# Graph attention in two layers: merge scaling by ScalarE's copies, sums over heads by TensorE, moved copies

### What is the reference?

```python
# x: 4096 x 64 f32; adj: 4096 x 4096 int32 (here 0 or 1)
h = relu(layernorm(x))                       # layer 1: one head
Wh = h @ W
e = leaky_relu((Wh @ a_src)[:, None] + (Wh @ a_dst)[None, :], 0.2)
x = x + elu(softmax(where(adj > 0, e, -9e15), axis=1) @ Wh)
h = relu(layernorm(x))                       # layer 2: 8 heads, classes by adj
Q, K, V = (h @ w + b for w, b in ((Qw, Qb), (Kw, Kb), (Vw, Vb)))
S1 = einsum('id,kdh->ikh', Q, a[:, :512, :])
S2 = einsum('jd,kdh->jkh', K, a[:, 512:, :])
k = clip(adj, 0, 7)
e = leaky_relu(S1[i, k[i, j]] + S2[j, k[i, j]], 0.2)   # 4096 x 4096 x 8, 0 where adj < 0
out = einsum('ijh,jhd->ihd', softmax(e, axis=1), V.reshape(4096, 8, 64))
x = x + out.reshape(4096, 512) @ Pw + Pb
```

### What was edited?

On ScalarE, the copy of each group of new sums from PSUM becomes eight copies that scale by the factor of their head, and the old sums O are scaled by four copies per head, one head per tile; VectorE adds the two, one group of two heads at a time, and GpSimd's merge goes. The projections of g=0 stand at tiles 2, 3, 6, 8, 10, 12 of g=1 and those of g=1 at tiles 2, 3, 12, 15, 18, 21 of g=2, the weights' sums first. In the tail TensorE adds old and new sums over the heads by matmuls with the identity. Several copies and small steps of layer 1 and of g=0 move.

```diff
-    MERGE = 14
+    MERGE = 8
+    TURNS = (2, 5, 0, 1, 3, 4)
+    FIRST_TURNS, LATER_TURNS = (2, 3, 6, 8, 10, 12), (2, 3, 12, 15, 18, 21)
+    OLD_P = 5
...
-                    link.mark(nc.gpsimd.tensor_tensor(O[:, b], O[:, b], fa, ALU.mult))
-                    link(nc.gpsimd.tensor_tensor(accT[:, b], accT[:, b], fb, ALU.mult))
-                    link(nc.gpsimd.tensor_tensor(O[:, b], O[:, b], accT[:, b], ALU.add))
...
-            SQUARES_AT = {(0, 5): 0, (1, 1): 1, (1, 3): 2, (2, 0): 3}
+            SQUARES_AT = {(0, 4): 0, (1, 1): 1, (1, 2): 2, (2, 1): 3}
...
+                        if p > 1:
+                            pair_hT(p - 2)
+                    if p == 0 and g == 0:
+                        weights_qk()
+                    if p == 0 and g == 1:
+                        weights_v()
...
-                    if p == 0 and g == 2:
-                        weights_qk()
                     if p == 0 and g == 3:
-                        weights_v()
-                    if p == 0 and g == 4:
                         weights_s()
...
+                    act.wait_ge(ab_done, g)
+                    act.wait_ge(merged, (g - 1) * 4)
+                    for i in range(IB):
+                        for e in range(2):
+                            w = nc.scalar.activation(accT[:, i, h + e, :], src[:, i, e, :], ACT.Copy,
+                                                     scale=ab[:, 1, i * H + h + e:i * H + h + e + 1])
+                    w.then_inc(accT_done, 1)
+
+                def old_sums(g, h):
+
+                    act.wait_ge(ab_done, g)
+                    act.wait_ge(accT_done, 6)
+                    act.wait_ge(merged, (g - 1) * 4)
+                    for i in range(IB):
+                        w = nc.scalar.activation(O[:, i, h, :], O[:, i, h, :], ACT.Copy,
+                                                 scale=ab[:, 0, i * H + h:i * H + h + 1])
+                    w.then_inc(old_scaled, 1)
...
-                    if jt in (4, 5, 8, 9):
-                        t_out({4: 4, 5: 5, 8: 6, 9: 7}[jt])
                     if jt == 4:
                         pair_elu(NP - 1)
-                    if jt == 7:
+                    if jt in (5, 6, 10, 11):
+                        t_out({5: 4, 6: 5, 10: 6, 11: 7}[jt])
+                    if jt == 8:
                         pair_hT(NP - 1)
...
-                        if g > 0 and 4 <= at < 10:
-                            transposed(g - 1, at - 4, at - 4)
                         if g > 1 and at == MERGE + 2:
                             factors(g - 1)
+                        if g > 1 and MERGE + 3 <= at < MERGE + 3 + H:
+                            old_sums(g - 1, at - MERGE - 3)
+                        turns = FIRST_TURNS if g == 1 else LATER_TURNS
+                        if g > 0 and at - 3 in turns:
+                            transposed(g - 1, TURNS[turns.index(at - 3)], turns.index(at - 3))
...
+                ADDS_AT = {(at + 4) * H + 4: m for m, at in enumerate(LATER_TURNS[2:])}
+
+                def add_sums(g, m):
+
+                    dve.wait_ge(accT_done, g * 6 + m + 3)
+                    dve.wait_ge(old_scaled, (g - 1) * H + 2 * m + 2)
+                    both = slice(2 * m, 2 * m + 2)
+                    nc.vector.tensor_tensor(O[:, :, both, :], O[:, :, both, :], accT[:, :, both, :], ALU.add)\
+                        .then_inc(merged, 1)
...
-                FINISH_AT, LN_AT = {24: 0, 25: 1, 26: 2, 27: 3, 28: 4, 30: 5}, 37
+                FINISH_AT, LN_AT = {24: 0, 25: 1, 26: 2, 27: 3, 28: 4, 30: 5}, 41
...
-                    if p in (32, 36):
+                    if p in (32, 40):
...
-                    if p == 80:
+                    if p == 92:
                         dve.wait_ge(t_sb, NI)
...
-                link.mark(nc.vector.tensor_tensor(O[:, :, 0:4, :], O[:, :, 0:4, :], accT[:, :, 0:4, :], ALU.add))
-                dve.wait_ge(old_s, IB * 4)
-                link(nc.vector.tensor_tensor(O[:, :, 4:H, :], O[:, :, 4:H, :], accT[:, :, 4:H, :], ALU.add))
-                link(nc.vector.tensor_reduce(res[:, :, :], O[:, :, :, :].rearrange("p b h f -> p b f h"), AX.X, ALU.add))
-                nc.vector.tensor_tensor(res[:, :, :], res[:, :, :], x1[:, :, :], ALU.add).then_inc(fstep, 1)
+                dve.wait_ge(total_ps, 1)
+                nc.vector.tensor_tensor(res[:, :, :], ps[:, 0, 0:IB * F].rearrange("p (b f) -> p b f", f=F), x1[:, :, :],
+                                        ALU.add).then_inc(fstep, 1)
...
                         weights(1).then_inc(den_done, 1)
-                        values(0).then_inc(pe_quad, 1)
+                        values(0, 0, 2)
...
+                        values(0, 2, 4).then_inc(pe_quad, 1)
                         values(1).then_inc(pe_quad, 1)
...
+                def total(a, h, first=False, last=False):
+
+                    return nc.tensor.matmul(ps[:, 0, 0:IB * F], identF[:, :], a[:, :, h, :], start=first, stop=last)
+
+                for m in range(2):
+                    pe.wait_ge(new_s, m + 1)
+                    for h in (2 * m, 2 * m + 1):
+                        total(accT, h, first=(h == 0))
+                pe.wait_ge(old_p, 1)
+                for h in range(OLD_P):
+                    total(O, h)
+                pe.wait_ge(new_s, 3)
+                for h in (4, 5):
+                    total(accT, h)
+                for h in range(OLD_P, H):
+                    pe.wait_ge(old_s, (h - OLD_P + 1) * IB)
+                    total(O, h)
+                pe.wait_ge(new_s, 4)
+                total(accT, 6)
+                total(accT, 7, last=True).then_inc(total_ps, 1)
```

More of the change, by code:

```diff
@@ L204, in graph_attention_share @@
         ld_w0, ld_w1, ld_pb, consts = sem("ld_w0"), sem("ld_w1"), sem("ld_pb"), sem("consts")
-        vstep, gstep, fstep = sem("vstep"), sem("gstep"), sem("fstep")
+        vstep, fstep, old_scaled = sem("vstep"), sem("fstep"), sem("old_scaled")
         pool_id, ident = sem("pool_id"), sem("ident")
@@ L237, in graph_attention_share @@
         fab_made, old_p, old_s = sem("fab_made"), sem("old_p"), sem("old_s")
-        scaled = sem("scaled")
+        scaled, new_s, total_ps = sem("scaled"), sem("new_s"), sem("total_ps")
         den_done, den_tr, den_got, proj_ps = sem("den_done"), sem("den_tr"), sem("den_got"), sem("proj_ps")
@@ L356, in _ @@
                                     pattern=[[-1, P]], channel_multiplier=1).then_inc(ident, 1)
-            link = Chain(pool, gstep)
             def program(kvals):
                 segs = segments(kvals)
-                base = link.n
-                def merge(b):
-                    fa, fb = (ab[:, m, b * H:(b + 1) * H].unsqueeze(2).to_broadcast([P, H, F]) for m in range(2))
-                    link.mark(nc.gpsimd.tensor_tensor(O[:, b], O[:, b], fa, ALU.mult))
-                    link(nc.gpsimd.tensor_tensor(accT[:, b], accT[:, b], fb, ALU.mult))
-                    link(nc.gpsimd.tensor_tensor(O[:, b], O[:, b], accT[:, b], ALU.add))
[L372 to L376, removed]
+                pool.wait_ge(merged, 4 * (len(segs) - 2))
                 pool.wait_ge(fab_made, 1)
                 nc.gpsimd.tensor_tensor(
[L380 to L383, removed]
+                    O[:, :, 0:OLD_P, :], O[:, :, 0:OLD_P, :],
+                    fab[:, 0, :].rearrange("p (b h) -> p b h", h=H)[:, :, 0:OLD_P].unsqueeze(3)
+                    .to_broadcast([P, IB, OLD_P, F]), ALU.mult).then_inc(old_p, 1)
             both_paths(pool, program)
@@ L567, in _ @@
                         sums_out(p - 1)
+                        if p > 1:
[4 more added lines that the diff above has]
+                        weights_v()
                     if p == 0 and g < 4:
                         values0(2 * G8 + 4 * g, 2 * G8 + 4 * g + 4)
-                    if p == 0 and g == 6:
+                    if p == 0 and g == 5:
                         h_means()
@@ L664, in transposed @@
                     act.wait_ge(acc_tr, g * 6 + turn + 1)
-                    if g >= 2 and turn == 0:
-                        act.wait_ge(merged, g - 1)
-                        act.wait_ge(scaled, g)
                     tr = ps[:, 6 + turn % 2, :].rearrange("p (b c) -> p b c", b=IB)
                     Q = b // 3
[L670 to L676, removed]
@@ L677, in transposed @@
-                    nc.scalar.activation(dst, src, ACT.Copy).then_inc(accT_done, 1)
+                    if b % 3 == 2:
+                        if g >= 2:
+                            act.wait_ge(scaled, g)
+                        nc.scalar.activation(
+                            (den if g == 0 else denT)[:, :].rearrange("p (b h) -> p b h", h=H)[:, :, 4 * Q:4 * Q + 4],
+                            tr.rearrange("p b (h r) -> p b h r", r=32)[:, :, :, 0], ACT.Copy).then_inc(accT_done, 1)
+                        return
@@ new lines, in transposed @@
+                    h = 4 * Q + 2 * (b % 3)
+                    src = tr.rearrange("p b (h f) -> p b h f", f=F)
```

(82 more changed lines are left out.)

12 lines of the change are left out of this document (4 added, 8 removed).

### What did one profiled run look like?

The page is one execution under the profiler, slowest core; times in us unless marked ns, Lnnn a source line. Parts: engine busy times, 40 slices in busy tenths (PEclk is TensorE's granted clock), DMA queues, the critical chain, the costliest instruction groups (busy, mean ns, idle before and its releaser), DMA issues.

```text
span 656.7 us, 9533 instructions; the slowest of 8 cores (653.2 to 656.7 us)
## 1 busy us (share of the span) xinstructions
PE 597.7 (91%) x3542; PEld 199.0 (30%) x3542; DVE 579.4 (88%) x862; ACT 423.4 (64%) x893; POOL 22.5 (3%) x19
## 2 busy tenths in 40 slices
PE   5568999987999969979998999999999999799994
PEld 4223433223332412422222233332233322132222
DVE  6893797897699797969989999999988999999987
ACT  4785969779387654934567866774965664466613
POOL 0000000000000000000000000000000008300001
PEclk9797899997999999998999999999999999999998
DMA  8999789999999732100000300000000000000000
GB/s 252 305 333 292 258 264 338 309 344 345 307 346 346 283 129 81 48 1 0 1 1 0 129 1 1 1 1 0 1 1 1 1 2 0 1 1 1 1 1 12
DMA packets 11765, 77.84 MB, mean 119 GB/s; under 512 B 2137, under 2 KB 2169, under 8 KB 3138
## 3 DMA queue, kind: packets, MB, share of 16 engines
q1 hardware_dynamic: 11714, 77.18, 35.1%
HBM read 76.88 MB, written 0.29 MB: 118 GB/s over the span
## 4 chain that ended last, share of the span: by engine, by line
PE 57%; DVE 16%; DMA 12%; ACT 7%; issue 6%; SPq 1%; DVEq 0%; ACTq 0%
PE ps L1492 31%; PE ps L1499 16%; DMA raw<-in_adj 12%; DVE T L864 6%; DVE T L995 4%; ACT pos L400 3%; PE ps L1299 2%; PE ps L1309 2%; PE ps L1535 2%; DVE T0s L995 2%; ACT bt L493 1%; PE ps L1356 1%; ACT R L624 1%; PE ps L1377 1%; DVE res L1164 1%
## 5 line engine op out<-in xcount | busy, mean ns | idle before, releaser
L995 DVE SCALAR_TENSOR_TENSOR T<-R,th,M 128x512 f32<-128x512 f32 x336 | 233.8, 765 | 3.4 <-PE ps L1499 3.4
L864 DVE SCALAR_TENSOR_TENSOR T<-r,th,pos 128x1024 f32<-128x1024 f32 x128 | 159.0, 1278 | 38.8 <-PE ps L1309 25.1
L1492 PE MATMUL ps<-T,Ws 128*64 128x512 f32 x672 | 152.8, 598 | 5.3 <-DVE T L995 5.2
L400 ACT ACTIVATE pos<-raw 128x2048 bf16<-128x2048 int32 x64 | 120.6, 1906 | 51.9 <-DVE T L864 34.6
L648 ACT ACTIVATE Ws<-h,bt 128x64 f32<-128x64 f32 x512 | 129.4, 335 | 22.1 <-PE ps L1492 11.5
L1299 PE MATMUL ps<-T,wh 128*64 128x512 f32 x512 | 124.4, 618 | 6.0 <-DVE T L864 5.9
L995 DVE SCALAR_TENSOR_TENSOR T0s<-R,th,M 128x512 f32<-128x512 f32 x176 | 119.9, 744 | 2.5 <-PE ps L1499 2.0
L1499 PE MATMUL ps<-T,bt 128*32 128x512 f32 x672 | 81.8, 604 | 5.8 <-DVE T L995 5.8
L1492 PE MATMUL ps<-T0s,Ws 128*64 128x512 f32 x352 | 80.8, 597 | 1.4 <-DVE T0s L995 1.2
L638 ACT ACTIVATE M<-Mt,onesF 128x512 bf16<-128x512 bf16 x64 | 46.2, 722 | 51.9 <-DVE T L995 34.2
L1492 PEld LDWEIGHTS ps<-T,Ws 128*64 128x64 f32 x672 | 45.8, 136 | 104.6 <-issue 100.8
(11 more groups left out here) (217 smaller groups left out, 310.4 us busy)
## 6 DMA issues: line engine op xcount, KB each, us to landing
raw<-in_adj SPq DMA_DIRECT2D x64, 1024.0 KB, 16.8
R<-row_scores SPq DMA_DIRECT2D x3, 2048.0 KB, 8.8
r<-layer_row_scores SPq DMA_DIRECT2D x3, 512.0 KB, 20.0
xs<-in_x SPq DMA_DIRECT2D x2, 512.0 KB, 5.4
A0s<-in_qkv SPq DMA_DIRECT2D x1, 390.0 KB
bt<-in_a SPq DMA_DIRECT2D x1, 256.0 KB
row_scores<-sT SPq DMA_DIRECT2D x1, 144.0 KB
bt<-in_Pw SPq DMA_DIRECT2D x1, 128.0 KB
```

What stands on the lines that cost most here:

```text
L400: nc.scalar.activation(pos[:, u // 2 % PN, :, u % 2 * CH:(u % 2 + 1) * CH], raw[:, u % RS, :, :], ACT.Relu)\
L864: nc.vector.scalar_tensor_tensor(out=T0[:, num % TS, :], in0=r0[:, p % 2, :], scalar=th0[:, jt:jt + 1], in1=pos[:, (p * NG1 + jt // UJ) % ...
L995: p = nc.vector.scalar_tensor_tensor(out=T[u][:, h, :], in0=R[g % 2][:, h, :], scalar=th[:, jt, S * H + h:S * H + h + 1], in1=M[:, u, :], ...
L1492: last = nc.tensor.matmul(ps[p0:p0 + F, 3 * Q + hh // 2, :], Ws[:, u, h, :], T[u][:, h, :], start=(jt == j0), stop=(jt == j1 - 1))
```

### How long did it take before?

| | us |
|---|---|
| median of 3 runs (lowest, highest) | 661.56 (657.98, 663.54) |
| profiled execution, its own time | 658.59 |
| its span on the slowest core | 656.7 |
| PE busy | 597.7 (91%) |
| DVE busy | 579.4 (88%) |
| ACT busy | 423.4 (64%) |
| POOL busy | 22.5 (3%) |
| one tile of layer 2, DVE: 8 operations from 541.20 | 5.38 |
| 16 ScalarE copies of 128x64 in the tail (L747) | 3.93 |
| one VectorE addition of 128x1024 in the tail (L1161) | 1.22 |
| TensorE's idle time before 52.31 (released by ScalarE's copies of the weights, L462) | 9.01 |

### What did the forecast say?

It took adjacency transfers to pace layer 1 and TensorE, otherwise without a gap, to lose time in the later stretches. It wrote 661.6 - 4 - 4 - 2 + 0.5 = 651.5, then said 653.5 us, range 646.5 to 660.5.

### What happened to the run time?

Faster: a run takes 4.2% less time than it did.

The kernel after takes 634.23 us (median of 4 runs, 633.06 to 634.65) against 662.55 us for the kernel before on the same chip: a ratio of 0.9581, 95% interval 0.953 to 0.9632. It is faster by 4.2%, outside the stated range. The profiled execution took 634.54 us.

What follows compares the result with a forecast made beforehand.

Steps and rivals of the forecast that it cites:

- the four places where time would move: Merge in the last segment, start of the second layer, first layer, tail: 4, 4 and 2 us gained, 0.5 lost.
- Layer 1: First layer, at the adjacency transfers' pace: earlier copies of the weights should give back about 2 us.
- The first segment of layer 2: Start of the second layer: ELU ahead of score copies on ScalarE, later on VectorE, maxima later; 4 us gained.
- The merge: Last segment: removing twelve GpSimd operations returns about 4 us; VectorE's four 128x512 additions in exchange should mostly hide.
- The tail: After the last scaling: VectorE's 7.1 us go, TensorE's sums queue behind projections, about 7.4 plus 0.4; perhaps 0.5 us lost.
- The strongest way to the other side: Last segment: ScalarE's scaled copies deliver late, four 2.5 us stalls; early weights wait delays casts: 665 us; slower-by-over-1% chance 0.08.
- The deduction for gains that meet the next limit: Whole kernel: part of the returned time usually meets the next limit, so 653.5 us was forecast instead of 651.5.

### Why was the prediction wrong?

The direction was right and so were the four places where time would move, but the forecast of 653.5 us (646.5 to 660.5) missed 634.2. The sizes of the terms failed, layer 1 above all, and a deduction on top of the sum made it worse. (The terms of the sum, 661.6 - 4 - 4 - 2 + 0.5, also give 652.1 and not 651.5.)

**Layer 1 is the main cause: 13.0 us, priced at 2.** With all of its moves and nothing else, the kernel took 648.7 us against 661.7. The step of the prediction that failed was to read one wait of TensorE (9 us, for ScalarE's copies of the weights) and to take half of ScalarE's later idle time for data, 4.5 us, as its price. That idle time was not the price: at the same cast 3.3 us of it are still there in the kernel after. Two things were missed.

First, the price of the wait stood elsewhere, in the transfers. While TensorE waited, VectorE could fill no buffer and ScalarE's casts released no space for adjacency data, and from 66 to 92 us the transfers were busy for only 71% of the time; 29% of 26 us is 7.5 us that a stage at the transfers' pace doesn't get back. That is the slowest core, where the wait was 9.0 us; the other seven waited 5.4 to 7.9 us and were at 83 to 90%. With these copies alone moved the share rose to 0.99 or more on every core and the kernel took 655.3 us, 6.4 less by the medians and 3.2 to 7.0 by the ratio's interval.

Second, there was a second wait of the same kind that the prediction never looked at: TensorE waited 4.4 us, until 159.4 us, for one ScalarE copy of 0.6 us, of the transposed h, queued behind three casts and a square. The granted clock was on average 0.68 over 154 to 170 us; in the kernel with the weights' copies moved, where the wait of 4.0 us ended at 152.8 us, it was 0.50 until 165 us, the lower of its two levels, 1.2 GHz, and a group of eight matmuls took 3.68 us instead of 1.94. VectorE then had work for 5.5 us of 16, and casts piled up: the data were in at about 222 us, the last cast began at 229.4. With this copy and its like in the next pair moved as well the kernel took 649.7 us, another 5.6 less, the clock stayed at 1.00 behind the former wait, and the last cast began at 223.7 with the data in no earlier. The Trainium skill ("TensorE: Matmul & The Clock Gate", part 1) says that the array's clock has these two levels and that recent idleness brings the lower; the trace agrees with 0.50.

The other moves of layer 1 are worth 1.0 us in all. They took away most of a third wait (4.5 us, 0.5 with them, for a copy of the early maximum on VectorE), and the way from the last cast to the first table of layer 2 fell to 20.2 us from 22.0 before and from 22.3 to 23.2 with only the two kinds of copies moved; the next segment gave most of that back, as told below. Which of them did it was not run apart. The kernel after still has a wait of this kind, 4.3 us between 60 and 120 us, for a ScalarE copy out of PSUM; no run shows its price.

Why the medians show more than a profile does: without the moves, the eight cores of one execution began their last cast anywhere from 229.9 to 233.8 us, in another with the same layer 1 from 229.1 to 237.0; after the change from 222.0 to 223.4. The slowest of the eight sets the time. On the average of the eight cores the last cast moved from 231.1 to 228.6 us by the weights' copies and to 222.4 by the copies of the transposed h as well, so for a typical core the second wait was the dearer one, and the first cost most on the slowest.

**The first segment of layer 2: 7.1 us in the kernel after, 9.3 by itself, priced at 4.** The cause was right: VectorE waited 5.8 us for ELU's part on ScalarE and 4.4 us in three waits of the maxima (1.8, 1.8, 0.8), and with these moves alone the stage fell from 111.6 to 102.3 us and the kernel to 649.8 us. The size was off because only the TensorE idle time of one stretch, 290 to 310 us, 3.9 of 20 us, was counted; 4.5 us more stood from 310 to 370 us. VectorE has almost no slack here (eight operations in 5.38 us per tile against TensorE's 5.4), so each microsecond that it idles comes back as a late tile, and those waits sum to 10.2. Some of it is given back: with all of layer 1's moves in, TensorE gets to this segment before ScalarE has made its copies, waits 4.1 us and goes on at the lower clock (0.53 on average over 255 to 260 us in the kernel after). The stage is 2.6 us longer with layer 1's moves alone (114.2 against 111.6), and 2.2 longer in the kernel after than with this segment's moves alone (104.5 against 102.3). With only the two kinds of copies moved it kept its 111.6 us on all eight cores, so it is the other moves of layer 1 that bring this wait. It is of the size by which the parts, 13.0 + 11.9 + 5.5 = 30.4 us, exceed the whole, 28.3; but each part is known to some 2 to 4 us only, so the sum does not prove it.

**The merge: 5.4 us, priced at 4.** The mechanism held. GpSimd's operations slowed VectorE's (thirteen took 15.60 us, most of it beside GpSimd, and 8.70 without it), TensorE lost its feed, and with the merge simply left out the last segment fell from 179.6 to 174.2 us. The new merge in ScalarE's and VectorE's free time gives the same 174.2. The price was the TensorE idle time of 550 to 570 us alone, 3.8 us of it; the stage lost 5.4. Of the rest, 0.65 us stood in the next 10 us; the remaining 0.9 is not placed. The Trainium skill ("SBUF — State Buffer", Who interferes with whom) says that a VectorE instruction with two SBUF inputs contends with a GpSimd instruction that reads SBUF; these traces agree, with four such operations in 6.33 us from 558.6 us on, 1.58 each against 0.67. They also show that the delay can fall on the other side: from GpSimd's start at 543.9 us to 546.5 VectorE's operations kept their 0.67 us, and GpSimd's first took 3.56, where its later ones took 1.03 to 1.76.

**The tail: no gain, as forecast.** VectorE's adding and reducing over the heads is replaced by sixteen matmuls behind the projections, and the tail went from 15.7 to 15.8 us where 0.5 more was expected.

**The strongest way to the other side did not happen.** ScalarE was to come late with masks and scaled values in every third tile. It put 33.7 us of work into 40 us (500 to 540), and TensorE had no gap there. **The deduction for gains that meet the next limit** (2 us) had no row behind it; the one real limit of that sort cost about as much (2.2 to 2.6 us, the wait at the start of layer 2), but the gains summed beneath it were far too small.

### What carries over to other kernels?

Find every wait of the engine that feeds the others, also in a stage that seems to run at the pace of its transfers, and follow each on: the price of a 9 us wait was a transfer hole that showed from 14 us behind it on, and the price of a 4 us wait was some 13 us at half clock. Look at all cores, since the slowest sets the time: the first wait, 5.4 to 9.0 us on the eight, left transfer shares from 0.90 down to 0.71. Small copies that TensorE waits for belong ahead of large independent work in their engine's program, not behind it. Where two engines run at the same pace (5.38 and 5.4 us per tile), count the idle time of both, not only that of the one called the bottleneck.

### What did the runs show of the hardware?

- A wait of 4.04 us on a TensorE busy until then was followed by a granted clock of 0.50 from its end at 152.8 us to 165 us, although TensorE was busy through all of it, and of 1.00 from 166 us on. The same work without the wait ran at 1.00.
- Beside GpSimd's 128x512 operations even VectorE's 128x32 ones took 1.02 to 1.26 us; without it they took 0.17 to 0.19. VectorE's 128x512 ones took up to 1.76 us instead of 0.67, but not all: those beside GpSimd's first operation kept 0.67 (that operation took 3.56 us itself), and three that followed one by one on 128x32 ones took 0.74, as they did without GpSimd (0.75).
- 64 ScalarE copies of 128x64 with a scale of their own per head, four in 1.05 us from SBUF and eight in 1.72 us from PSUM, were free in a segment paced by TensorE: 174.2 us with them and with no merge at all.
